# Two dense positions instead of one per body of three gathered positions, with layout and key matmuls on both row halves

**Profile.** One profiled execution on the slowest core, in us unless ns is written; L12 is line 12 of the kernel. 1 busy time (PEld: TensorE's weight loads), 2 busy tenths in 40 slices (PEclk: granted clock), 3 DMA queues, 4 the chain that ended last, 5 costly groups with the idle time before them and its releaser, 6 DMA issues.

```text
span 9927.6 us, 181548 instructions
## 1 busy us (share of the span) xinstructions
PE 7452.1 (75%) x50642; PEld 6873.7 (69%) x50642; DVE 6959.4 (70%) x34073; ACT 4359.9 (44%) x13446; POOL 7102.5 (72%) x7037
## 2 busy tenths in 40 slices
PE   8976777777777777777777777777777777777775
PEld 8954767777676776667776667666666677676664
DVE  4576777777777777777777777777777777777773
ACT  2252444444444444444444444444444444444442
POOL 0054777777777777777777777777777777777777
PEclk9998888888888888888888888888888888888887
DMA  5523555555555555555555555555555555555554
GB/s 182 167 83 102 181 170 171 171 170 165 167 172 169 170 170 168 167 169 169 169 171 167 168 171 170 168 166 170 168 168 170 171 172 166 167 170 171 172 170 125
DMA packets 581800, 1635.65 MB, mean 165 GB/s; under 512 B 137620, under 2 KB 180888, under 8 KB 580632
## 3 DMA queue, kind: packets, MB, share of 16 engines
q0 software_dynamic: 328704, 898.02, 30.2%
q1 hardware_dynamic: 201024, 692.28, 21.7%
q10 hardware_dynamic: 51016, 32.95, 1.1%
HBM read 1585.48 MB, written 18.61 MB: 162 GB/s over the span
## 4 chain that ended last, share of the span: by engine, by line
POOL 62%; issue 19%; DVE 4%; PE 4%; DMA 2%; ACT 1%; POOLq 0%; DVEq 0%; ACTq 0%
POOL big L963 62%; PE ps L1136 1%; DMA big<-in_table,scratch 1%; DVE big L1342 1%; PE ps L1174 1%; DVE big L1358 1%; PE ps L1119 1%; ACT scratch L1049 1%; DVE scratch L1329 0%; DMA scratch<-hmid 0%; DVE scratch L1244 0%; POOLq L110 0%; DVE scratch L1239 0%; PE ps L1152 0%; PE ps L1111 0%
## 5 line engine op out<-in xcount | busy, mean ns | idle before, releaser
L963 POOL DMA_INDIRECT big<-in_table,scratch x6848 | 6909.5, 1009 | 2135.3 <-issue 2126.8
L1358 DVE CUSTOM_DVE_ANT_0 big<-big,scratch 128x128 f32<-128x128 f32 x6848 | 1528.1, 289 | 1478.1 <-DMA big<-in_table,scratch 1378.1
L1174 PE MATMUL ps<-big,scratch 128*128 128x128 f32 x13696 | 2059.2, 314 | 135.8 <-ACT scratch L1049 95.0
L1049 ACT ACTIVATE scratch<-ident,scratch 128x128 f32<-128x128 f32 x6848 | 2092.9, 389 | 26.0 <-DVE scratch L1373 0.3
L1174 PEld LDWEIGHTS ps<-big,scratch 128*128 128x128 f32 x13696 | 1942.6, 226 | 212.2 <-ACT scratch L1049 93.0
L1152 PE MATMUL ps<-scratch 64*128 64x128 f32 x8960 | 1383.9, 336 | 414.1 <-DVE big L1342 389.9
L1342 DVE TENSOR_TENSOR big<-big,ps 128x512 f32<-128x512 f32 x1120 | 1392.6, 1292 | 357.7 <-PE ps L1152 357.7
L1152 PEld LDWEIGHTS ps<-scratch 64*128 64x128 f32 x8960 | 1217.0, 235 | 578.2 <-DVE big L1342 450.1
L1136 PE MATMUL ps<-scratch,big 128*128 128x128 f32 x8960 | 1294.1, 309 | 419.3 <-ACT big L1024 324.7
L1136 PEld LDWEIGHTS ps<-scratch,big 128*128 128x128 f32 x8960 | 1229.9, 221 | 471.9 <-ACT big L1024 344.8
L1119 PE MATMUL ps<-keys,scratch 128*128 128x256 f32 x2272 | 802.8, 515 | 976.4 <-DVE scratch L1244 766.9
(11 more groups left out here) (108 smaller groups left out, 6135.7 us busy)
## 6 DMA issues: line engine op xcount, KB each, us to landing
big<-in_down_t SPq DMA_DIRECT2D x560, 512.0 KB
big<-in_up_t SPq DMA_DIRECT2D x560, 512.0 KB
big<-in_table,scratch POOLq DMA_INDIRECT x6848
big<-in_x SPq DMA_DIRECT2D x168, 448.0 KB, 3.9
scratch<-hmid ACTq DMA_DIRECT2D x177, 64.0 KB, 4.0
out_h<-scratch ACTq DMA_DIRECT2D x142, 64.0 KB, 1.8
big<-scratch SPq DMA_DIRECT2D x35, 256.0 KB, 2.3
scratch<-big SPq DMA_DIRECT2D x35, 256.0 KB, 2.3
```

Of the source, the lines that this page charges most:

```text
L963: pool.indirect_dma_start(out=rows[:, k, :], out_offset=None, in_=table, in_offset=bass.IndirectOffsetOnAxis(ap=experts[w.buf][:, k:k + 1] ...
L1049: last = nc.scalar.activation(diag[:, i * P:(i + 1) * P], m.ident[:, :], ACT.Copy, scale=value[:, i:i + 1])
L1174: last = pe.matmul(up_ps, diag[:, i * P:(i + 1) * P], rows[:, head * TOPK + k, D:ROW], start=(head == 0 and k == 0), stop=(head == HEADS - ...
L1358: last = dve.tensor_tensor_reduce(row, row, xn[w.buf], 1.0, 0.0, ALU.mult, ALU.add, x[:, k:k + 1])
```

**Timings so far.**

| | before |
|---|---|
| time, median of 3 runs | 9969.26 us |
| span of the profiled execution | 9927.6 us |
| the profiled execution's own time | not given on the page; the runs lie at 9935.53 to 9975.86 us |
| busy share PE / DVE / ACT / POOL | 75% / 70% / 44% / 72% |
| chain that ended last | POOL 62% (L963, the gather), issue 19% |
| DMA, mean | 165 GB/s |

**Computes.**

```python
sub_scores = jnp.einsum('nhcf,hcef->nhce', qh, keys)      # 8 heads, 2 halves, 128 keys of 64 numbers
s, idx = jax.lax.top_k(sub_scores, K)                     # K = 8
all_scores = (s[:, :, 0, :, None] + s[:, :, 1, None, :]).reshape(-1, H, K * K)
all_idx = (idx[:, :, 0, :, None] * E + idx[:, :, 1, None, :]).reshape(-1, H, K * K)
best_s, best_pos = jax.lax.top_k(all_scores, K)
indices = jnp.take_along_axis(all_idx, best_pos, axis=-1)
w_down = w_down_embed[indices]
w_up = w_up_embed[indices]
x = jax.nn.gelu(jnp.einsum('nd,nhkd->nhk', q_tok, w_down))
out = jnp.einsum('nhk,nhkd->nd', x * jax.nn.softmax(best_s, axis=-1), w_up)
```

**Modification.** A body has 3 gathered and 2 dense positions (28 bodies and again 2 gathered positions behind them), and each dense one gets 12 of the 24 head times. The preparations rise from 4 to 5 per body. The two 64-row layout matmuls of an item alternate between the two halves of the array's rows, and the key scores use 64-row halves in place of a key matrix half filled with zeros.

```diff
-GATHERED = 3
-ROUND_POS = GATHERED + 1
+GATHERED, DENSE = 3, 2
+ROUND_POS = GATHERED + DENSE
 STEPS = GATHERED * HEADS
+DENSE_STEPS = STEPS // DENSE
...
-DOWN_AT = {0: 3, 1: 2, 2: 3, 3: 3, 4: 3, 5: 2}
-UP_AT = {17: 2, 18: 2, 19: 3, 20: 3, 21: 2, 22: 2, 23: 2}
+DOWN_AT = {0: 4, 1: 4, 2: 4, 3: 4}
+UP_AT = {8: 4, 9: 4, 10: 4, 11: 4}
...
-LAY_AT = [12, 14, 16, 17, 18, 20, 21, 22, 23, 24, 25, 26, 28, 29, 30, 32]
-MAKE_AT = [9, 11] + LAY_AT[:-2]
-SCALE_AT = [11] + LAY_AT[:-1]
-WEIGH_AT = LAY_AT[1:] + [33]
+LAY_AT = [8, 8, 9, 9, 10, 10, 11, 11, 12, 12, 13, 13, 14, 14, 15, 15]
+MAKE_AT = [6, 7] + LAY_AT[:-2]
+SCALE_AT = [7] + LAY_AT[:-1]
+WEIGH_AT = LAY_AT[1:] + [16]
...
 def items_at(places, w, half_step):
-    return [c for c, p in enumerate(places) if w.dense and p == half_step]
+    return [c for c, p in enumerate(places) if w.dense and p == half_step % (2 * DENSE_STEPS)]
...
 def share(table, at):
+    at %= DENSE_STEPS
...
-        dense_xT = take(P)
+        dense_xT = [take(P) for _ in range(DENSE)]
...
                 for i in range(HALF_HEADS):
                     head = half * HALF_HEADS + i
-                    last = pe.matmul(s_ps[:, 2 * i:2 * i + 2, :], qT[:, head * P:(head + 1) * P],
-                                     m.keys[:, head, :], start=True, stop=True)
+                    for c in range(2):
+                        part = slice(P // 2 * c, P // 2 * (c + 1))
+                        last = pe.matmul(s_ps[:, i, c, :], qT[part, head * P:(head + 1) * P],
+                                         m.keys[part, head, :], start=True, stop=True)
...
             def lay_out(w, c):
...
-                for side in range(2):
-                    part = slice(P // 2 * side, P // 2 * (side + 1))
-                    n = 2 * c + side
-                    pe.wait_ge(v_done, w.r * (2 * ITEMS) + (n + 1))
-                    if n == G_BANKS - 1:
-                        pe.wait_ge(dense_read, w.r + 1)
-                    for i in range(HOT):
-                        last = pe.matmul(work_ps[n % G_BANKS][:, i, :], hot1[c % HOT_BUFS][part, i * EXP:(i + 1) * EXP],
+                pe.wait_ge(v_done, w.d * (2 * ITEMS) + (2 * c + 2))
+                if c == G_BANKS // 2:
+                    pe.wait_ge(dense_read, w.d + 1)
+                for i in range(HOT):
+                    for side in range(2):
+                        part = slice(P // 2 * side, P // 2 * (side + 1))
+                        last = pe.matmul(work_ps[(2 * c + side) % G_BANKS][:, i, :],
+                                         hot1[c % HOT_BUFS][part, i * EXP:(i + 1) * EXP],
                                          hot2[c % HOT_BUFS][part, i * EXP:(i + 1) * EXP], start=True, stop=True)
-                    last.then_inc(g_made, 1)
+                        if i == HOT - 1:
+                            last.then_inc(g_made, 1)
```

More of the change, by code:

```diff
@@ L164, in build_embed @@
         N_CONST, N_POS_IN = 16 * 5, 16 * 2
-        N_WEIGHTS = 16 * (5 + len(attn_w) + 2)
+        N_WEIGHTS = 16 * (5 + len(attn_w) + 1)
         block = ctx.enter_context(nc.Block())
@@ L193, in _ @@
             act.dma_start(m.bq[:, :], bq).then_inc(weights_in, 16)
[L194 to L197, removed]
+            act.dma_start(m.keys[:, :, :], keysT).then_inc(weights_in, 16)
             act.sem_inc(act_copied, T_RING)
@@ L216, in _ @@
         def _(pool):
-            pool.memset(m.keys[:, :, :], 0.0).then_inc(zeroed, 1)
             pool.memset(m.ident[:, :], 0.0).then_inc(zeroed, 1)
-            pool.wait_ge(zeroed, 2)
+            pool.wait_ge(zeroed, 1)
             pool.affine_select(out=m.ident[:, :], in_=m.ident[:, :], compare_op=ALU.not_equal, fill=1.0,
@@ L739 @@
 STEPS = GATHERED * HEADS
+DENSE_STEPS = STEPS // DENSE
 NORM, SECOND_HALF, TOP_A, TOP_B, PAIRS_PHASE, INDEX = range(6)
-PREP_AT, DENSE_PREP_AT, SPLIT_AT = 5, 0, 6
+PREP_AT, SPLIT_AT = 5, 6
+PLACE_1, PLACE_2 = (2, 4, 5), (4, 5, 7)
 HALF_HEADS = HEADS // 2
-SPLIT_STEP = (GATHERED - 1) * HEADS + SPLIT_AT
 CHUNK_BLOCKS = 8
@@ L793, in __init__ @@
         self.last = last
+        self.prepared_side = 1 if buf == 0 else 0
     def target(self, ahead):
@@ L799, in target, with enter, split_round @@
         return r * ROUND_POS + buf, buf, r
+    def enter(self, at):
+        self.side = at // DENSE_STEPS
+        self.d = self.r * DENSE + self.side
+    def split_round(self):
+        if not self.dense or self.buf == 1 or self.last and self.buf == GATHERED - 1:
+            return None
+        return self.r * DENSE + 1 if self.buf == 0 else self.r * DENSE + DENSE
     def preparations(self, head):
@@ L805, in preparations @@
         if head < PREP_AT:
-            phase, q, ahead = head + HEADS - PREP_AT, self.r * ROUND_POS + (2 + self.buf), 1
+            phase, q, ahead = head + HEADS - PREP_AT, self.r * ROUND_POS + PLACE_1[self.buf], 1
             if not self.dense:
-                q -= 1
+                q = self.r * ROUND_POS + 1
         else:
-            phase, q, ahead = head - PREP_AT, self.r * ROUND_POS + (3 + self.buf), 2
-            if self.buf == GATHERED - 1 and not self.last:
-                q += 1
+            phase, q, ahead = head - PREP_AT, self.r * ROUND_POS + PLACE_2[self.buf], 2
         if phase <= INDEX and (self.dense or self.buf + ahead < TAIL_POS):
+            if self.last and self.buf == GATHERED - 1 and ahead == 2:
+                q = self.r * ROUND_POS + (ROUND_POS + 1)
             found.append((q, phase, False) + self.target(ahead))
-        if self.dense and not self.last and self.buf == GATHERED - 1 and DENSE_PREP_AT <= head < DENSE_PREP_AT + INDEX:
-            found.append((self.r * ROUND_POS + (ROUND_POS + 1), head - DENSE_PREP_AT, True,
-                          self.r * ROUND_POS + (ROUND_POS + GATHERED), GATHERED, None))
+        if self.split_round() is not None and head < INDEX:
+            place, pos = (3, 4) if self.buf == 0 else (ROUND_POS + 1, ROUND_POS + 3)
+            found.append((self.r * ROUND_POS + place, head, True, self.r * ROUND_POS + pos, GATHERED, None))
         return found
@@ L923, in build_experts @@
         q_ps = m.ps[:, 1, :].rearrange("p (h i) -> p h i", i=P)
-        s_ps = m.ps[:, 2:4, :].rearrange("p b (h e) -> p (b h) e", e=EXP)
+        s_ps = m.ps[:, 2:4, :].rearrange("p c (h e) -> p h c e", e=EXP)
         up_ps = m.ps[:, 4, 0:D]
@@ L935, in _, with stream @@
         def _(sp):
-            def stream(r):
+            def stream(d):
                 for c in range(ROUND_CHUNKS):
@@ L943, in stream @@
                     if 0 <= old < TABLE_CHUNKS:
-                        sp.wait_ge(s_made, r * S_BANKS + (old + 1) * (CHUNK_BLOCKS // BANK_BLOCKS))
+                        sp.wait_ge(s_made, d * S_BANKS + (old + 1) * (CHUNK_BLOCKS // BANK_BLOCKS))
                     else:
                         old = c if old < 0 else old - TABLE_CHUNKS + CHUNK_RING
-                        sp.wait_ge(up_used, r * TABLE_CHUNKS + (old + 1))
+                        sp.wait_ge(up_used, d * TABLE_CHUNKS + (old + 1))
                     sp.dma_start(ring[:, c % CHUNK_RING].rearrange("p b k -> p (b k)"),
                                  src[:, at:at + CHUNK_BLOCKS * P]).then_inc(chunk_in[c % CHUNK_RING], 16)
-            with sp.Fori(0, ROUNDS) as r:
-                stream(r)
+            with sp.Fori(0, ROUNDS * DENSE) as d:
+                stream(d)
         @block.gpsimd
@@ L1000, in store_and_load @@
                 r = w.r if w.buf else w.r - 1
+                at = w.buf * HEADS + head
                 if not (w.first and w.buf == 0):
@@ L1003, in store_and_load @@
                         act.wait_ge(sum_read, w.tile + SUM_CREDIT)
-                        act.dma_start(out[:, w.pos - 1 if w.buf else w.pos - 2, :], h_buf[b]).then_inc(h_stored[b], 16)
+                        act.dma_start(out[:, w.pos - 1 if w.buf else w.pos - (DENSE + 1), :], h_buf[b]).then_inc(h_stored[b], 16)
                     if head == 4 and w.dense and not (isinstance(r, int) and r == ROUNDS - 1 and b >= TAIL_POS):
@@ L1007, in store_and_load @@
                         load(b, (r + 1) * ROUND_POS + b)
[L1008 to L1018, removed]
+                if at == 3 and not w.first or at == DENSE_STEPS + 3 and w.dense:
+                    act.wait_ge(dense_read, w.d + 1)
+                    pos = w.r * ROUND_POS + (-1 if at == 3 else GATHERED)
+                    act.dma_start(out[:, pos, :], dense_res).then_inc(dense_stored, 16)
+                if w.dense and at % DENSE_STEPS == 6:
+                    if not (w.first and at == 6):
+                        act.wait_ge(dense_stored, w.d * 16)
+                    pos = w.r * ROUND_POS + (GATHERED + at // DENSE_STEPS)
+                    act.dma_start(dense_res, hmid[:, pos, :]).then_inc(dense_res_in, 16)
+                if w.buf and head == 4 and w.dense and not w.last:
+                    act.wait_ge(xn_made, w.r * ROUND_POS + (4 if w.buf == 1 else 7))
```

(82 more changed lines are left out.)

**Predicted.** The prediction took down, weighing and up, following each other through one buffer, as the bound: 181 us per dense position, 362 us per body, so 1114 + 28 x 362 = 11250 us, range 10450 to 11950 us.

**Effect.** Run time went up by 19.1%.

The change makes the kernel slower: 11868.34 us, median of three runs (11847.22 to 11876.83), against 9969.26 us; the ratio is 1.1914, with a 95% interval of 1.1882 to 1.1947.

A forecast was written before the change was run, and what follows sets the result against it.

The forecast's parts named there:

- The gather no longer sets the pace: Whole body: gathers paced the old 253 us body; if they still did, time would fall by 1771 us; expected not.
- the 234.3 us that the prediction calls issue: Gathers before the change: 769 take 778.7 us plus 234.3 us of issue, 1.317 us each.
- Down and up are paced by TensorE, 95 us: Down and up of a dense position, eight head times: 37.5 + 30.1 + 8 x 3.4 = 95 us of TensorE.
- TensorE's other work: TensorE's rest in a body, beside dense-position work: 82 us, 3.4 us per head time.
- The weighing is paced by VectorE, 82 us: Weighing of a dense position, four head times: 58 us of items plus 4 x 6 = 82 us of VectorE.
- VectorE's other work in a body: VectorE beside weighing and code making: 121 us per body, about 143 with five preparations, 6 us per head time.
- Some 4 us for hand-overs: Allowance added to down, weighing and up: some 4 us per dense position, giving 181 us.
- Outside the bodies: Time not in the loop's bodies: 1114 us, expected to stay unchanged.
- The row halves hardly count: Matmuls on row halves shorten TensorE's layout, where VectorE sets the pace, so they should hardly matter.
- The other side: Phases overlap until only engine sums bind: 290 us a body, ending at 9230 us; chance of faster by over 0.5%: 0.11.

**Why the prediction was right, and which of its terms were off.**

The prediction was 11250 us, slower by an eighth, with a range up to 11950 us. The measured 11868 us, slower by 19%, lies near the upper end. The mechanism was right: a chain of phases too long for the time of the gathers. One term of its sum, for the hand-overs, was a third of what it should have been, another came out nearly right partly by luck, and what it said of the row halves was wrong.

**The main cause.** A dense position's down (TensorE), weighing (VectorE) and up (TensorE) follow each other through one buffer, and the change gives them half the head times. From one dense position to the next they take 53.0 + 95.1 + 45.4 = 193.5 us on average. So a body takes 387 us for 5 positions (77 each), where the body before took 252 us for 4 (63 each). The removal of work shows the serial chain: with half of VectorE's weighing left out the kernel took 11039 us, 829 less; with half of TensorE's up matmuls left out 11553 us, 316 less and none of it in the weighing. The new bodies with the layout matmuls in their old order took 11518 us, and the new order in the old bodies 9909 us, so most of the slow-down comes from the bodies. No engine is full (TensorE 70%, VectorE 66%, GpSimd 47% busy).

**"The gather no longer sets the pace."** Right. GpSimd's share of the chain went from 62% to 1%; GpSimd waits 123 us per body for row buffers that TensorE's late sums free. (Of the 234.3 us that the prediction calls issue, 233.1 are; the pace of the gather before is the same by either.)

**"Down and up are paced by TensorE, 95 us."** The two took 53.0 + 45.4 = 98.4 us, but the nearness is partly luck, as two errors cancel. TensorE was busy for only 83.6 of them, 11 less than the forecast had: a down matmul took 287 ns instead of 311, with granted clocks of 0.90 to 1.00 in the down and up phases of one body where one body before had 0.86 and 0.90, and TensorE's other work came to 2.6 us per head time instead of 3.4, though the forecast had not even raised it for the fifth preparation. And TensorE stood idle for 15 us per dense position, which the forecast put at nothing. About half of that lies in the up phase that ends a body (56.2 us, 42.1 of them busy, against 34.8 and 34.3 for the first of a body). There the activations of a coming position are loaded only one head time ahead of their use, and TensorE stands idle where the loop starts anew: ahead of its first two matmuls in a body, 25 times each, 111.2 and 72.9 us in all, and the loop goes back to its start 25 times. Three lines of the timeline after, each with the idle time before it:

```profile
4386.90 0.35 DVE L1251 TENSOR_SCALAR scratch<-scratch,stat,rstd 128x128 f32<-128x128 f32 x1 [7.13 <-DMA scratch<-hmid]
...
4428.39 0.47 PE L1120 MATMUL ps<-ident,scratch 128*128 128x128 f32 x1 [4.53 <-issue]
...
4431.83 0.57 PE L1154 MATMUL ps<-scratch,big 128*128 128x128 f32 x1 [2.96 <-issue]
```

**"The weighing is paced by VectorE, 82 us."** Right: VectorE is busy for 82.5 us of a weighing phase on average. The 143 us that the forecast has for VectorE's other work in a body, a figure for which the prediction shows no row, came to about 138 (257 us busy, less 119 of weighing and code making).

**"Some 4 us for hand-overs."** This term, for which the prediction gives no working, was too small, and makes most of the 618 us by which the forecast fell short. VectorE stands idle for about 13 us of each weighing (95.1 - 82.5; 93.2 - 80.0 and 98.2 - 85.0 in the two of one body), mostly waiting for the layout. The 9 us that were missing make some 500 us in 56 dense positions, and the 3.4 us of down and up 190. Outside the bodies it was the other way: 1032 us instead of 1114.

**"The row halves hardly count."** Wrong for the kernel after. In the old bodies they were worth 0.2% (ratio 0.9982), with the layout a third shorter. In the new ones the order that comes with them costs: with the layout put back to one side after the other the kernel took 11518 us, 351 less, though TensorE's layout took 69 us longer in three bodies. The pair of sides has to wait for one more weighing and releases both banks only at its end, and two weighings in a row leave VectorE nothing to do meanwhile. With code makings put between the weighings, row halves kept, it took 11491 us, and the weighing phase was 5.5 us shorter. So 5 to 6 of VectorE's 13 idle us are accounted for; what makes the others stays open, and so does whether the two cures add up, which wasn't tried.

The Trainium skill, "TensorEngine Tiling (Array Packing)", section "PSUM Bottleneck", says that tiling speeds up TensorE but not the reading of PSUM. The traces agree: with the row-half order put into the kernel before, the layout fell from 40.3 to 26.8 us per dense position, while one weighing instruction, which reads its banks, stayed at 1.29 us.

**The other side.** The prediction's way to a faster kernel was that the phases overlap until only the engines' sums bind, 290 us a body. They don't. VectorE was busy 257 us and TensorE 270 us of one body of 390 us.

**What to carry to other kernels.**

Before a second unit of work goes into the idle shares of a body, add up the dependent phases of one unit, each at the engine that paces it there; the idle shares lie in phases in which another engine must finish first. Expect idle time inside a phase where two engines hand banks to each other one or two at a time, and look at what the pacing engine has to do during each hand-over. A faster order of matmuls can lose when it releases its results later.

**What the runs showed of the hardware.**

TensorE's granted clock was low where it waited most: 0.62 in the weighing, where it was busy 52.0 of 93.2 us, and 0.97 and 1.00 in down and up of the first dense position, where it was busy 44.8 of 51.0 and 34.1 of 34.3 us. The row-half matmuls of one item (sixteen in the trace) took 2.08 us at 4288.47 us, at a granted clock of 0.50, the lower of the two levels (1.2 GHz), after TensorE had waited 6.60 us for VectorE. They took 1.16 us at 4301.13 us, at 1.00, the upper level (2.4 GHz), after it had worked from 4297.28 us on without a wait. On average such a matmul took 404 ns in the new bodies, where the weighing had a granted clock of 0.63, and 368 ns in the old bodies with the same order, where it had 0.75.

With the sides alternating in the old bodies, layout time fell by a third (161.1 to 107.0 us in four bodies) rather than by half, and the key matmuls, whose zero half went away too, from 87.6 to 51.6 us.

Where the loop goes back to its start, TensorE stood idle for 4.4 us ahead of its first matmul and for 2.9 us ahead of its second, on average of 25 times, and waited for nothing that the profile shows.
